# Value strips of the first three chunks loaded back from GpSimd's DMA queue

**Profiler page.** How to read it: one execution, slowest core, us unless ns; L and a number is a source line. 1 busy time by engine, 2 the same in 40 slices (tenths; PEclk the granted TensorE clock), 3 DMA queues, 4 the chain that set the end, 5 groups by cost and what they waited for, 6 DMA issues and landing times.

```text
span 549.0 us, 11615 instructions
## 1 busy us (share of the span) xinstructions
PE 428.5 (78%) x3622; PEld 348.8 (64%) x3623; DVE 383.6 (70%) x1276; ACT 258.2 (47%) x458; POOL 286.7 (52%) x342
## 2 busy tenths in 40 slices
PE   2584699899869974958131499999999999999293
PEld 1232654684558443946131399999999999997152
DVE  5897337596789888976757577777666666666444
ACT  6664167457635752024110266566656666664010
POOL 8240032023000077777777777737777743777874
PEclk9699579859985997657655599999999999999778
DMA  7298567829760449269967246767777766654224
GB/s 182 46 379 209 82 235 272 148 113 324 176 118 2 55 126 204 70 105 222 283 205 241 72 145 228 233 209 217 226 225 233 229 213 209 216 180 150 58 57 110
DMA packets 107999, 96.20 MB, mean 175 GB/s; under 512 B 34482, under 2 KB 82866, under 8 KB 107954
## 3 DMA queue, kind: packets, MB, share of 16 engines
q1 hardware_dynamic: 95154, 62.09, 42.9%
q0 software_dynamic: 12800, 33.57, 18.7%
HBM read 44.25 MB, written 51.38 MB: 174 GB/s over the span
## 4 chain that ended last, share of the span: by engine, by line
PE 48%; DVE 23%; DMA 7%; ACT 7%; SPq 6%; issue 4%; POOL 4%; POOLq 0%; DVEq 0%
PE bank L562 14%; PE bank L582 10%; PE bank L550 5%; PE bank L573 5%; PE bank L1604 4%; POOL vbd L411 4%; DMA kbd<-k_strips 3%; DVE wall L975 2%; SPq L662 2%; ACT wall L1418 2%; DMA k_strips<-wall 1%; DMA vbd<-slot_rows,rows 1%; PE bank L1584 1%; SPq L655 1%; SPq L696 1%
## 5 line engine op out<-in xcount | busy, mean ns | idle before, releaser
L97 POOL DMA_INDIRECT slot_rows<-xn,rows x128 | 125.6, 982 | 97.0 <-DVE rows L1160 58.6
L411 POOL DMA_INDIRECT vbd<-slot_rows,rows x128 | 125.3, 979 | 59.9 <-issue 32.3
L562 PE MATMUL bank<-wall,amp 128*128 x512 | 88.4, 316 | 0.0
L562 PEld LDWEIGHTS bank<-wall,amp 128*128 128x128 f32 x512 | 77.6, 192 | 0.6 <-issue 0.3
L467 DVE COPY qs<-bank 128x512 f32<-128x512 f32 x64 | 44.2, 691 | 39.6 <-PE bank L582 39.0
L421 ACT ACTIVATE amp<-bank 128x512 f32<-128x512 f32 x64 | 38.2, 597 | 70.0 <-PE bank L550 69.9
L582 PE MATMUL bank<-wall,amp 88*128 x512 | 67.7, 275 | 0.5 <-DVE qs L467 0.5
L834 POOL DMA_DIRECT2D slot_rows<-pos x32 | 17.3, 547 | 97.0 <-ACT wall L1408 73.9
L582 PEld LDWEIGHTS bank<-wall,amp 88*128 88x128 f32 x512 | 62.3, 192 | 1.2 <-issue 1.2
L1604 PE MATMUL bank<-qs,kbd 128*32 128x16 f32 x1024 | 47.5, 248 | 17.0 <-DMA kbd<-k_strips 17.0
L1604 PEld LDWEIGHTS bank<-qs,kbd 128*32 128x32 f32 x1024 | 46.8, 204 | 20.4 <-DMA kbd<-k_strips 18.1
(11 more groups left out here) (263 smaller groups left out, 697.4 us busy)
## 6 DMA issues: line engine op xcount, KB each, us to landing
slot_rows<-pos POOLq DMA_DIRECT2D x32, 512.0 KB, 5.1
kbd<-slot_rows SPq DMA_DIRECT2D x64, 256.0 KB, 3.0
slot_rows<-qs SPq DMA_DIRECT2D x64, 256.0 KB, 2.2
wall<-in_wpack SPq DMA_DIRECT2D x22, 256.0 KB
q_strips<-wall SPq DMA_DIRECT2D x16, 256.0 KB, 3.2
qs<-q_strips SPq DMA_DIRECT2D x16, 256.0 KB
k_strips<-wall SPq DMA_DIRECT2D x8, 256.0 KB, 4.1
kbd<-k_strips SPq DMA_DIRECT2D x16, 128.0 KB, 6.4
```

Of the source, the lines that this page charges most:

```text
L97: g.indirect_dma_start(out=slots_d[m // 2][:, :], out_offset=at_k, in_=xn2[:, i, :], in_offset=None)\
L411: nc.gpsimd.indirect_dma_start(out=back[:, m % BACK, :], out_offset=None, in_=slots_d[q // 2][:, :], in_offset=at_k).then_inc(back_in[m % ...
L562: ins = t.matmul(bank[2 + 2 * (r4 % 2) + n // 2][:, n % 2 * 2 * NI:(n % 2 + 1) * 2 * NI], slot_xT[:, r4 % 2, n * P:(n + 1) * P], up_cols[: ...
```

**Timings so far.**

| what | before |
|---|---|
| time, median of 3 runs (lowest to highest) | 551.55 us (551.34 to 553.69) |
| the profiled execution's own time; its span | 550.77 us; 549.0 us |
| mean granted TensorE clock | 0.837 |
| busy: TensorE, its weight loads, VectorE | 428.5, 348.8, 383.6 us |
| busy: ScalarE, GpSimd | 258.2, 286.7 us |
| chain that ended last: PE, DVE, DMA, ACT, SyncE's issues, POOL | 48, 23, 7, 7, 6, 4% |
| of it: kbd<-k_strips; k_strips<-wall; value strips issued, L696 | 3; 1; 1% |

**Reference program.**

```python
x = x + attn(layernorm(x))      # 2048 tokens, E = 128, 8 heads of 16
x = x + ffn(layernorm(x))       # 64 experts, top 8, and two shared ones

def attn(h):
    q, k, v = split(h @ W_qkv.T + b_qkv)            # each [B, S, 8, 16]
    qq, kq, vq = normed * exp(1j * phases)          # of q, k, v
    q_ent, k_ent = entangle(qq), entangle(kq)       # 3 rounds of gates between heads
    coh = exp(1j * angle(sum(vq, heads)))
    for c in range(4):
        scores = abs(einsum('bsid,bsjd->bsij', conj(qa), ka) * ...) ** 2 * SCALING
        w = sqrt(softmax(scores) + 1e-12) * cos(...)
        weighted = einsum('bsij,bsjd->bsid', w, vq)  # heads against heads, per token
        final += sup_w[c] * clip(abs(weighted * coh), 1e-6, 1) * exp(1j * angle(...))
    return real(final) @ W_out.T + b_out
```

**Modification.** The 16 loads of a chunk's value strips become a function that takes the issuing engine. GpSimd issues them for chunks 0, 1 and 2, as the first thing in its stage; SyncE issues them for chunk 3, at the place where it did, with a semaphore of its own. `weigh` waits on the semaphore that belongs to its chunk.

```diff
+        def values_back(eng, f, done):
+            eng.wait_ge(v_stored, f * 16 + 16)
+            if not has_before(f):
+                eng.wait_ge(zeroed, 2)
+            if has_before(f):
+                eng.wait_ge(r_ps, f * 2)
+            strips = v_d[bass.ds(f * CHUNK, CHUNK), :].rearrange("(s h n f) (j d) -> s h f j n d", s=S, h=2, f=2,
+                                                                 j=HEADS)
+            for s in range(S):
+                for n4 in range(N4):
+                    p0, t8 = 32 * n4 + 8 * s, (n4 % 2) * 4 + s
+                    eng.dma_start(vbd[p0:p0 + HEADS, :, t8, :], strips[s, n4 // 2, n4 % 2]).then_inc(done, 16)
...
             def values_in(f):
-                sp.wait_ge(v_stored, f * 16 + 16)
-                sp.nop(nofuse=True)
...
-                        sp.dma_start(vbd[p0:p0 + HEADS, :, t8, :], back[s, n4 // 2, n4 % 2])\
-                            .then_inc(v_loaded, 16)
+                values_back(sp, f, v_last)
...
                 if w is not None:
                     measured(w)
-                if b is not None:
-                    values_in(b)
                 if f is not None:
                     keys_queries(f)
...
             def stages(f=None, b=None, w=None):      # GpSimd's
+                if b is not None:
+                    values_back(pool, b, v_loaded)
                 if f is not None:
                     for k in range(DEPTH):
                         blanks(f, k)
                     bias(f)
...
                 if r == 0:                           # TensorE's weigh(b, r)
-                    pe.wait_ge(v_loaded, b * 256 + 256)
+                    if b < NCHUNK - 1:
+                        pe.wait_ge(v_loaded, b * 256 + 256)
+                    else:
+                        pe.wait_ge(v_last, 256)
                     pe.wait_ge(am_ready, b + 1)
```

More of the change, by code:

```diff
@@ L291, in attention @@
         slots_blank = [sem(f"slots_blank{h}") for h in range(HALVES)]
-        v_stored, v_loaded = sem("v_stored"), sem("v_loaded")
+        v_stored, v_loaded, v_last = sem("v_stored"), sem("v_loaded"), sem("v_last")
         k_stored, k_loaded = sem("k_stored"), sem("k_loaded")
```

**Predicted.** The prediction took a chain hopping between engines, through key strip stores and loads in the first stage, to bound the attention stages. 551.55 + 2.5 (chunk 0) - 0.5 (chunk 1) = 553.5 us, range 549.3 to 557.5.

**After the run.** The edit cost 1.8% of the run time.

| what | before | after |
|---|---|---|
| time, median of 10 runs (lowest to highest) | 551.57 us (549.93 to 554.07) | 561.53 us (559.74 to 564.98) |
| ratio to before, 95% interval | | 1.0179 (1.0154 to 1.0205) |
| the profiled execution's own time; its span | 550.77 us; 549.0 us | 558.87 us; 557.1 us |
| mean granted TensorE clock | 0.837 | 0.828 |
| busy: TensorE, VectorE, GpSimd | 428.5, 383.6, 286.7 us | 429.9, 385.4, 321.7 us |

The account below looks back on a forecast made before the run.

Parts of the forecast that it names:

- First chunk, a loss of 2.5 us: Chunk 0: 16 loads at 39 to 60 us cross with awaited strips; half of 4.7 us DMA time, 2.5 us, lost.
- Second chunk, a gain of 0.5 us: Chunk 1: SyncE, freed of 13.5 us of value loads, starts query strip stores 1 to 2 us sooner; 0.5 us gained.
- VectorE sets the pace there: Behind chunk 1's loads VectorE is busy 20.7 of the next 22 us, limiting the gain to 0.5 us.
- SyncE issues the loads well ahead of its next stores; nothing is gained: Chunk 2: SyncE already issues these loads well before its next stores, so moving them to GpSimd gains nothing.
- The blank stores: Chunk 1: GpSimd's blank stores, issued later behind 20 us of value loads, drift towards the query strips; no separate size.
- The strongest counter-case: Chunk 0's loads fill DMA gaps free; third chunk's earlier strips bring 2.5 us: 549.0 us. Faster by over 0.5%: chance 0.15.

**Why the prediction was wrong.**

**The main cause.** What made the kernel slower is the time at which GpSimd issued the loads. With the same 48 loads on GpSimd's queue, but those of the first chunk held until its key strips had landed and those of the third until VectorE had finished its router, the ratio fell from 1.0179 to 1.0033 (1.0000 to 1.0066), 8.0 of 9.9 us. Early loads of the first chunk crowd the strips that the first pattern waits for; those of the third, and the bias add behind them, stall VectorE in its router, and TensorE, idle meanwhile, goes on at its low clock. One chunk at a time from GpSimd, the ratios are 1.0052, 1.0054 and 1.0097; above 1 they add up to 0.0203, near the 0.0179 of the change. By these medians the third chunk is the largest part, with intervals that overlap (1.0066 to 1.0129 against 1.0020 to 1.0085 and 1.0023 to 1.0085).

**Forecast: 553.5 us, 549.3 to 557.5. Measured: 561.53 us**, on the side forecast, 4 us outside the range.

**First chunk, a loss of 2.5 us: right in mechanism, and in size for this chunk alone.** The prediction had the 16 small loads cross with the query and key strips while the DMA engines were 90% busy, and took half of their 4.7 us of DMA time as lost. The DMA share of 45 to 61 us rose from 0.90 to 1.11, the four query stores took 4.3 us to land instead of 3.0 (medians), and the first pattern began at 62.7 instead of 59.2 us. With this chunk alone on GpSimd the kernel took 554.08 us, 2.5 us above before (1.1 to 4.7 by the interval). In the changed kernel, holding these loads back brought 5.1 us (ratio 1.0086, 1.0060 to 1.0112), nearly twice as much in ratio, and no run says why. So the close hit is in part luck: it took half of the DMA time without a reason of its own, and spread the loads over 20 us, where GpSimd spent 0.7 us a load instead of 1.3 and was done in 11, all of it ahead of the first pattern. Nor were the 4.7 us the loads' alone: without them the same stretch, 61 to 70 us, still shows 0.21 x 9 = 1.9 us, and the share of 45 to 61 us rose by 0.21 x 16 = 3.4 us. The Trainium skill's page "DMA: Bandwidth & Descriptors", section "Queues, rings and completion order", says that each DMA engine takes turns between the queues that have work; the longer landing of the query stores agrees.

**Second chunk, a gain of 0.5 us: wrong in sign.** The step "VectorE sets the pace there" was right: with this chunk alone on GpSimd the pattern's strips landed 5.1 us sooner (SyncE began their stores at 141.4 instead of 143.8 us) and TensorE only waited longer for VectorE, 3.26 us. The kernel took 554.79 us, 3.2 us above before, where a gain of 0.5 us was forecast. What this consists of is not settled: the trace of that kernel, its fastest execution, shows 0.24 us at 202 us and 1.7 us in its span. In all seven traces with this chunk on GpSimd TensorE waits 0.5 to 2.8 us for the load of `yin` behind it, where before it did not; but with the third chunk alone on GpSimd it waits 0.65 us too. Over all ten traces the wait follows when GpSimd's blank stores are issued: 0.4 us behind that load it took 3.2 us and nothing waited, within 0.2 us of it it took 4.4 to 4.7 us, and 0.4 to 0.5 us ahead of it 6.1 us. No run moves the blank stores alone, so whether this is what the second chunk costs stays open.

**Third chunk, "SyncE issues the loads well ahead of its next stores; nothing is gained": the step that failed.** It was true of SyncE, and the prediction stopped there. It never asked what GpSimd's new work overlaps. The waits let it start when `weigh` of the chunk before ends, at 159 us, in the middle of VectorE's router, where VectorE was busy 20.7 of 22 us before the change: the stretch that could least bear a stall. The move was priced by what SyncE's queue wins, at nothing, without a term for VectorE. With this chunk alone on GpSimd the kernel took 556.57 us (ratio 1.0097). Its trace splits the loss of that stage into two halves. Two router operations of 0.3 to 0.4 us took 1.68 and 1.42 us, one while GpSimd issued and one beside the bias add that the loads had pushed there; VectorE fell back by 2.4 us. Then TensorE, which had stood idle for 2.8 us, did the next matmuls at the low clock, 2.0 us a pair instead of 1.1, and another 2.6 us went. In the changed kernel the idle stretch is 5.2 us, since the key strips of the third chunk came early, and the same work takes 8.4 us instead of 4.8. With the idle stretch filled by eight matmuls that nobody reads it took 4.9 us, and the kernel 558.96 us (1.0119; the interval, 1.0075 to 1.0164, overlaps that of the change, 1.0154 to 1.0205, so the low clock is shown by that stretch of the trace and not by the time). With the loads of the first and third chunks both held back, TensorE came out of the stage 4.2 us sooner than in the changed kernel, from an equal start: 1.8 us by VectorE, 2.4 us by the clock.

The Trainium skill's page "SBUF — State Buffer", section "SBUF: two separate sides", says that VectorE and GpSimd share a pair of ports under an exclusive lock: of an operation of VectorE with two SBUF inputs and one of GpSimd that reads SBUF, the one that starts first holds the pair to its end, and the other is blocked. The 2.13 us operation, which starts 0.35 us into GpSimd's bias add and ends 0.3 us behind it, agrees. The stall beside mere DMA issue, 1.72 us, looks the same, and the router had none when the issue was moved away (0.29 us); that it is the same lock is not shown.

**The blank stores** were expected to drift into the second stage's strips. They are issued 2.5 us later after the change (120.8 instead of 118.3 us), as everything is there, and the third chunk's key strips did not land later: its pattern started at 160.5 instead of 162.3 us.

**The strongest counter-case**, gaps of the DMA engines that take the first chunk's loads free of charge, and 2.5 us from earlier strips, did not come true in either half.

**What to carry to other kernels.**

Moving DMA issue to an idle engine moves it in time as well: the loads start when their waits allow (here at 39, 108 and 159 us, for data needed at 100, 150 and 214), and from there on ask what each of them meets: other transfers on the DMA engines, and operations of other engines that slow beside the issue. GpSimd was idle around 160 us, and it was no free place, as VectorE was busy 20.7 of 22 us there; a wait for a later event, which costs nothing while the data are not needed, can make the move harmless. A short stall in front of TensorE's chain may be paid twice: here 1.8 us of VectorE, and 2.4 us more as TensorE went on behind its pause at a granted clock of 0.50. And where one execution differs from the next by 3.5 us at a single load, a trace shows where time goes, and only the medians show how much an edit is worth.

**What was not expected of the hardware.**

- Issue of plain loads on GpSimd can stall a short VectorE operation by 1.1 to 1.4 us: 1.72 us for a 128x128 operation of 0.45, 1.68 for one of 0.32, 1.31 for a one-input 128x64 operation of 0.20. Most operations beside the issue were not touched.
- GpSimd issues an 8 x 32 x 16 strip load in 0.70 us (0.66 at least), less than one of its indirect scatters (0.98 us).
- TensorE's clock behind an idle stretch. With 2.5 us idle ahead of `pattern_max` (five filling matmuls, granted clock 0.99 in the 3.4 us of filling) the transposes still began at 2.4 GHz, and the next four entangle matmuls ran at 1.2 GHz. With 3.3 us idle, in the kernel with chunk 1 alone on GpSimd, the low clock came with the transposes and had ended before the entangle matmuls. With 1.5 us (chunk 0 alone) and 0.9 us idle all of it ran at 2.4 GHz.
- The load of `yin` took 3.2 us where GpSimd's blank stores were issued 0.4 us behind it and 6.1 us where they were issued 0.4 us ahead of it; that the one causes the other no run isolates.
